# Attention on one core: both key halves of the weighted sums in one burst, and the merge of heads in two parts at two steps

### Which function is being tuned?

```python
# layer 0
h = h + _L0_attn_ref(_layernorm(h), ...)   # q, k normalised per head
    logits = einsum('bhsd,bhtd->bhst', q, k) / sqrt(Dh)
    att = softmax(logits, axis=-1)
    out = einsum('bhst,bhtd->bhsd', att, v)
h = h + _L0_ffn_ref(_layernorm(h), ...)    # silu(gate) * up
# layer 1
h = h + _L1_attn_ref(h, ...)               # with its own layernorm
    scores = clip(einsum('bhqd,bhkd->bhqk', Q, K) * scale, -10, 10)
    attn = softmax(scores, axis=-1)
    out = einsum('bhqk,bhkd->bhqd', attn, V)
h = h + _L1_ffn_ref(h, ...)                # gelu
```

### What does the change do?

The two key halves of a group are now issued together, 8 matmuls in one burst at step 4t + 4 + LAG, where there were 4 at that step and 4 two steps later. The sums are thus complete two steps earlier, and the far halves and the merge with its reciprocal move two steps earlier too (far halves at 9 + LAG, 17 + LAG, 25 + LAG; merge and reciprocal one step later). The shuffle and the multiplication (now `divide`) are issued one step after the reciprocal. No matmul, element or copy is added or removed. The tail calls behind the last tile of each layer are joined in the same way.

```diff
--- before.py
+++ after.py
@@ -797,31 +797,30 @@
                                   qs[par][hh][0:self.KX, c * JJ + jj, bb * S:(bb + 1) * S], start=True, stop=True)
                 m.then_inc(s["sc"], 1)
 
-            def weighted(self, pe, i, t, kt, bank_free=None):
+            def weighted(self, pe, i, t, bank_free=None):
                 s, par = self.s, i % 2
                 bb, c, hh = t // 4, t // 2 % 2, t % 2
-                if kt == 0:
-                    pe.wait_ge(s["ex"], NS * i + 4 * t + 4 if self.first else 8 * i + t + 1)
-                    if t % 4 == 0:
-                        pe.wait_ge(s["vp"], 4 * i + 2 * bb + 2)
-                    if bank_free:
-                        pe.wait_ge(*bank_free)
-                    if hh == 0 and 4 * i + 2 * bb + c - 1 > 0:
-                        pe.wait_ge(s["nd"], 4 * i + 2 * bb + c - 1)
-                for jj in range(JJ):
-                    m = pe.matmul(self.avb[c][32 * jj:32 * jj + 32, hh * S:(hh + 1) * S], vp[par][:, bb, kt, c * JJ + jj, hh, :],
-                                  pr[:, t % PR, jj, kt * S:(kt + 1) * S], start=(hh == 0 and kt == 0), stop=(kt == 1),
-                                  skip_group_check=True)
-                if kt == 1:
-                    m.then_inc(s["av"], 1)
+                pe.wait_ge(s["ex"], NS * i + 4 * t + 4 if self.first else 8 * i + t + 1)
+                if t % 4 == 0:
+                    pe.wait_ge(s["vp"], 4 * i + 2 * bb + 2)
+                if bank_free:
+                    pe.wait_ge(*bank_free)
+                if hh == 0 and 4 * i + 2 * bb + c - 1 > 0:
+                    pe.wait_ge(s["nd"], 4 * i + 2 * bb + c - 1)
+                for kt in range(2):
+                    for jj in range(JJ):
+                        m = pe.matmul(self.avb[c][32 * jj:32 * jj + 32, hh * S:(hh + 1) * S], vp[par][:, bb, kt, c * JJ + jj, hh, :],
+                                      pr[:, t % PR, jj, kt * S:(kt + 1) * S], start=(hh == 0 and kt == 0), stop=(kt == 1),
+                                      skip_group_check=True)
+                m.then_inc(s["av"], 1)
 
             def weighted_at(self, pe, i, g, bank_free=None):
 
                 t, q = divmod(g - 4 - self.LAG, 4)
                 if t < 0:
                     i, t = i - 1, 8 + t
-                if i >= 0 and q % 2 == 0:
-                    self.weighted(pe, i, t, q // 2, bank_free)
+                if i >= 0 and q == 0:
+                    self.weighted(pe, i, t, bank_free)
 
             def project(self, pe, l, k):
                 s = self.s
@@ -1001,6 +1000,10 @@
                                        scalar=half_lo[:, 0:1], in1=far[:, c, :, :], op0=ALU.mult, op1=ALU.add).then_inc(s["nd"], 1)
                 v.wait_ge(s["nd"], 4 * i + n + 1)
                 v.reciprocal(rden[:, c, :], nd[:, c, 1, :]).then_inc(s["rd"], 1)
+
+            def divide(self, v, i, n):
+                s = self.s
+                bb, c = n // 2, n % 2
                 v.wait_ge(s["rd"], 4 * i + n + 1)
                 v.stream_shuffle(rown[:, c, :], rden[:, c, :], [(x + DH) % 32 for x in range(32)]).then_inc(s["rown"], 1)
                 v.wait_ge(s["rown"], 4 * i + n + 1)
@@ -1122,10 +1125,10 @@
                 a, b, l = i + 2, i + 1, i - 1
                 has_a, has_b, w = a < NT, b < NT, self.when(i)
                 self.exponentials(act, i, g)
-                if i and g == 3 + self.LAG:
+                if i and g == 1 + self.LAG:
                     self.far_halves(act, l, 3)
-                if g in (11 + self.LAG, 19 + self.LAG, 27 + self.LAG):
-                    self.far_halves(act, i, (g - 11 - self.LAG) // 8)
+                if g in (9 + self.LAG, 17 + self.LAG, 25 + self.LAG):
+                    self.far_halves(act, i, (g - 9 - self.LAG) // 8)
                 if has_a and g == w["QK"]:
                     for k in range(4):
                         self.copy_qk(act, a, k)
@@ -1157,12 +1160,16 @@
                         self.split_maxima(v, 0, 1)
                 if self.first and g == 6:
                     self.copy_maxima(v, i, 1)
-                if i and g == 4 + self.LAG:
+                if i and g == 2 + self.LAG:
                     self.normalise(v, l, 3)
+                if i and g == 3 + self.LAG:
+                    self.divide(v, l, 3)
                 if i and g in (13, 14):
                     self.update(v, l, g - 13)
-                if g in (12 + self.LAG, 20 + self.LAG, 28 + self.LAG):
-                    self.normalise(v, i, (g - 12 - self.LAG) // 8)
+                if g in (10 + self.LAG, 18 + self.LAG, 26 + self.LAG):
+                    self.normalise(v, i, (g - 10 - self.LAG) // 8)
+                if g in (11 + self.LAG, 19 + self.LAG, 27 + self.LAG):
+                    self.divide(v, i, (g - 11 - self.LAG) // 8)
                 if self.first and has_b and g == 19:
                     self.split_maxima(v, b, 0)
                 if i and g == self.MEAN + 1:
@@ -1624,13 +1631,11 @@
                         if 1 <= i <= 5 and g in (17, 29) and (i, g) != (5, 29):
                             ffn0.pe_turn(pe, 2 * (i - 1) + g // 29)
 
-                att0.weighted_at(pe, LAST, NS)
                 for i in range(NT):
                     for m in range(K0):
                         ffn0.pe_slot(pe, i, m)
                         if i == 0 and m == 0:
                             att0.weighted_at(pe, LAST, NS + 2)
-                            att0.weighted_at(pe, LAST, NS + 4)
                             att0.norm_back(pe, LAST - 1)
                         if i == 0 and m in (3, 4):
                             att0.project(pe, LAST, m - 3)
@@ -1679,13 +1684,11 @@
                         if 3 <= i <= 6 and g in (18, 24):
                             ffn1.pe_turn(pe, 2 * (i - 3) + g // 24)
 
-                att1.weighted_at(pe, LAST, NS + 1)
                 for i in range(NT):
                     for m in range(K1):
                         ffn1.pe_slot(pe, i, m)
                         if i == 0 and m == 0:
                             att1.weighted_at(pe, LAST, NS + 3)
-                            att1.weighted_at(pe, LAST, NS + 5)
                             att1.norm_back(pe, LAST - 1)
                         if i == 0 and m in (5, 6):
                             att1.project(pe, LAST, m - 5)
@@ -1807,6 +1810,7 @@
                         ffn0.dve_slot(v, i, m)
                         if (i, m) == (0, 0):
                             att0.normalise(v, LAST, 3)
+                            att0.divide(v, LAST, 3)
                             att0.ln.dve_scale(v, LAST - 1)
                         if i == 0 and m in (4, 5):
                             att0.update(v, LAST, m - 4)
@@ -1862,6 +1866,7 @@
                         ffn1.dve_slot(v, i, m)
                         if (i, m) == (0, 0):
                             att1.normalise(v, LAST, 3)
+                            att1.divide(v, LAST, 3)
                             att1.ln.dve_scale(v, LAST - 1)
                         if (i, m) == (0, 7):
                             att1.update(v, LAST, 0)
```

### What did one profiled run look like?

How to read it: one execution, slowest core, us unless ns; L and a number is a source line. 1 busy time by engine, 2 the same in 40 slices (tenths; PEclk the granted TensorE clock), 3 DMA queues, 4 the chain that set the end, 5 groups by cost and what they waited for, 6 DMA issues and landing times.

```text
span 1000.9 us, 19173 instructions
## 1 busy us (share of the span) xinstructions
PE 789.7 (79%) x6984; PEld 478.9 (48%) x6984; DVE 691.6 (69%) x1536; ACT 503.5 (50%) x1066; POOL 396.3 (40%) x625
## 2 busy tenths in 40 slices
PE   0665668898788888877778898587898788988896
PEld 0443234554554555543445565254454455445564
DVE  7856455766768668574467687968878878885443
ACT  1212343556565565545334464466676765555554
POOL 9400531345365443321344456222333333235553
PEclk9987587799999999867899899788978997579998
DMA  8000243034031240300000014523552234000111
GB/s 229 1 0 1 95 81 56 20 51 111 2 70 43 28 70 2 69 2 2 1 1 2 1 43 85 120 55 59 78 82 48 49 68 55 1 2 14 28 28 41
DMA packets 65342, 44.91 MB, mean 45 GB/s; under 512 B 10368, under 2 KB 63936, under 8 KB 65248
## 3 DMA queue, kind: packets, MB, share of 16 engines
q1 hardware_dynamic: 65248, 43.68, 21.7%
HBM read 30.05 MB, written 13.43 MB: 43 GB/s over the span
## 4 chain that ended last, share of the span: by engine, by line
PE 36%; DVE 26%; issue 11%; ACT 7%; POOL 6%; SPq 1%; DMA 1%; POOLq 0%; DVEq 0%; ACTq 0%
DVE rden L1003 6%; PE bank L812 6%; PE bank L796 5%; POOL r L1580 5%; PE bank L721 4%; DVE pr L992 4%; PE bank L1278 4%; PE bank L755 3%; DVE nd L1000 3%; PE bank L833 3%; PE bank L775 3%; PE bank L1293 2%; DVE rown L1005 2%; PE bank L243 2%; DVE mx L966 1%
## 5 line engine op out<-in xcount | busy, mean ns | idle before, releaser
L796 PE MATMUL bank<-qs,ks 114*128 114x164 f16 (+1 forms) x1024 | 160.1, 260 | 29.9 <-ACT pr L888 17.8
L812 PE MATMUL bank<-pr,vp 82*32 82x164 f32 x2048 | 143.4, 358 | 11.3 <-ACT pr L891 11.2
L966 DVE TENSOR_REDUCE mx<-bank 82x3 f32<-82x492 f32 (+1 forms) x192 | 113.2, 605 | 50.6 <-PE bank L755 49.4
L888 ACT ACTIVATE pr<-bank 82x328 f32<-82x328 f32 x256 | 106.0, 436 | 60.9 <-PE bank L796 58.4
L992 DVE TENSOR_SCALAR pr<-bank 82x328 f32<-82x328 f32 x256 | 112.8, 486 | 33.7 <-PE bank L796 33.5
L796 PEld LDWEIGHTS bank<-qs,ks 114*128 114x128 f16 (+1 forms) x1024 | 85.1, 105 | 104.9 <-ACT pr L888 32.0
L1042 POOL TENSOR_TENSOR ol<-on,oh 128x164 f16<-128x164 f32 x64 | 31.7, 496 | 210.1 <-ACT oh L925 210.1
L891 ACT ACTIVATE pr<-pr 82x1312 f32<-82x1312 f32 x64 | 82.9, 1295 | 41.5 <-DVE pr L992 41.0
L755 PE MATMUL bank<-ks,qs 112*128 112x164 f16 x512 | 73.3, 251 | 18.0 <-DVE mx L966 16.6
L1003 DVE RECIPROCAL rden<-nd 128x164 f32<-128x164 f32 x64 | 75.4, 1178 | 2.2
L1036 POOL TENSOR_TENSOR qkl<-qc,qkh 128x328 f16<-128x328 f32 x64 | 51.9, 813 | 61.3 <-ACT qkh L879 60.3
(11 more groups left out here) (236 smaller groups left out, 1696.9 us busy)
## 6 DMA issues: line engine op xcount, KB each, us to landing
qs<-bounce SPq DMA_DIRECT2D x112, 82.0 KB, 3.2
ks<-bounce SPq DMA_DIRECT2D x112, 82.0 KB, 3.9
bounce<-qkh SPq DMA_DIRECT2D x32, 164.0 KB, 2.3
bounce<-qkl SPq DMA_DIRECT2D x32, 164.0 KB, 2.8
out<-r SPq DMA_DIRECT2D x8, 320.0 KB
tx<-in_txt SPq DMA_DIRECT2D x4, 512.0 KB, 5.9
r<-in_L_ffn_w SPq DMA_DIRECT2D x2, 1024.0 KB, 7.7
xs<-in_x SPq DMA_DIRECT2D x3, 576.0 KB, 7.7
```

The source lines that it names most:

```text
L796: m = pe.matmul(self.expb[g % self.ER][:, kt * S:(kt + 1) * S], ks_flat[par][0:self.KX, k0:k0 + P], qs[par][hh][0:self.KX, c * JJ + jj, bb ...
L812: m = pe.matmul(self.avb[c][32 * jj:32 * jj + 32, hh * S:(hh + 1) * S], vp[par][:, bb, kt, c * JJ + jj, hh, :], pr[:, t % PR, jj, kt * S:( ...
L888: act.activation(pr[:, t % PR, jj, :], self.expb[g % self.ER][0:SH, 0:T], ACT.Exp, scale=DH ** -0.5).then_inc(s["ex"], 1)
L966: v.tensor_reduce(mx[:, bb, qt, 8 * hh + p0:8 * hh + p0 + n], self.maxb[u % 2][0:SH, 0:n * S].rearrange("p (h k) -> p h k", h=n), AX.X, AL ...
```

### What were the times without the change?

| | before |
|---|---|
| time, median of 3 runs | 1005.4 us (1004.49 to 1007.35) |
| profiled execution, its own time | 1002.75 us |
| its span | 1000.9 us |
| busy: TensorE (PE) | 789.7 us, 79% |
| busy: VectorE (DVE) | 691.6 us, 69% |
| busy: ScalarE (ACT) | 503.5 us, 50% |
| chain that ended last | PE 36%, DVE 26%, issue 11%, ACT 7%, POOL 6% |
| L812, weighted sums | 2048 records, 143.4 us |
| L796, scores | 1024 records, 160.1 us |
| L1003, reciprocal | 64 records, 75.4 us, 1178 ns each |

### Did it help?

Run time went up by 4.8%.

The changed kernel takes 1053.0 us (median of 4 runs, 1050.7 to 1054.2) against 1004.9 us for the kernel before on the same chip; the ratio is 1.048 with a 95% interval of 1.0455 to 1.0503. The profiled execution took 1054.2 us, its span is 1052.4 us. The loss (48 us by the medians, 51.5 us between the two profiled spans) lies in the two attention stages. Here a layer's stage runs from the start of its first exponential or clip to the start of its last. (So taken, the attention of layer 0 lasts to 475.5 us of the span before, later than the 440 us said ahead, and that of layer 1 starts at 623.4 us.) What lies between the stages took 148.0 us before and 147.8 us after, and what follows the second took 109.8 us in both.

A forecast was written before the change was run, and what follows sets the result against it. Neither TensorE nor VectorE alone was taken to bound the attention, but small waits passing between these two and ScalarE. Terms: 7 + 3 - 1 = 9 us saved, so 996 us, range 984 to 1007 us.

The forecast's parts named there:

- 7 us gained by the burst: TensorE's queue in attention: one joined burst saves 0.14 us for each of 128 groups, 18 us, some 7 us reaching the end.
- 3 us by the division one step later: VectorE's merges: a maximum or clip slips in behind the reciprocal, helping perhaps a third of 64 merges, 3 us.
- 1 us lost to starving engines: Attention: ScalarE and VectorE starve behind the longer burst, costing 1 us.
- the strongest way to the other side: Attention: halves do not overlap, the 0.84 us burst delays scores, clip or exponential idles; some 1013 us; chance of slower 0.16.

### Why was the prediction wrong?

The prediction was 996 us, 9 us faster. Measured: 1053.0 us, 48 us slower.

**The main cause, which the prediction did not consider at all, is where the moved merge lands in layer 1: inside the clips of a group.** The change moves the merge of heads two steps earlier. The sum of the prediction (7 us gained by the burst, 3 us by the division one step later, 1 us lost to starving engines) has no term for this move; it was put at nothing, without a reason.

A group's exponential can start only after its fourth clip. Before, the merge followed the fourth clip at its step, so that VectorE merged (2.4 us) while ScalarE took the 1.30 us exponential. Moved two steps earlier, the merge stands between the second and the third clip. It also cannot start before the far halves, and these stand on ScalarE behind the exponential of the group before. In one such place of the changed kernel the exponential starts at 825.44 us, the far halves at 827.12, the merge at 827.82 after 1.61 us of waiting for them, the third clip at 829.51 and the next exponential at 831.00: one loop through ScalarE and VectorE without overlap, 5.56 us long. The weighted sums are no part of it: in the whole changed kernel ScalarE waited for them once before far halves, for 0.8 us. The merge itself waited for far halves at 11 of the 32 merges of layer 1 (12.7 us in all); at the others only its own time stands before the clips.

The exponentials' wait for clips rose from 41.0 to 115.8 us. It rose only where a merge now stands among the clips: the idle time of ScalarE before the exponentials of these groups, every second one, was 102.2 us after 14.5, and before the others 14.2 us after 27.0. The test by a run: exchanging only the merge with the clip of its own step, in layer 1 of the kernel with the burst alone, took 1061.4 us instead of 1012.5. That exchange lengthened layer 1's stage by 50.6 us; moving the merge by two steps without splitting it lengthened it by 51.6 us.

The Trainium skill, "TensorE: Matmul & The Clock Gate", section "Architectural detail: the array is 16× 32×32, not 1× 128×128", says that ScalarE and VectorE run their queues strictly in order. By that rule, the trace agrees: the scores of the clip at 829.51 us were done by 825.77 us, and VectorE stood idle for 1.61 us before the merge of 827.82 us, yet the clip came only behind the merge and its reciprocal.

**The burst's own saving was right in size, and wrong in what it is worth.** Forecast: 0.84 us for two half bursts, 0.70 us for one whole. Measured: 0.69 us in the burst of 826.79 us, and 0.70 us for most bursts at the full clock. But of the 7 us that were to reach the end nothing did: with the burst alone the kernel took 1012.5 us, 9 us more than before. With the burst alone TensorE was busy for 16.8 us less in layer 1 (203.5 after 220.3), at a granted clock of 0.85 instead of 0.82, which is part of that saving; but the stage shrank by only 3.1 us, and TensorE's idle time there rose from 47.3 to 61.0 us. The prediction let about 40% of the saving in both layers reach the end. In layer 0 the sign was wrong: with the burst alone its stage took 328.8 us after 314.5, with TensorE's busy time unchanged (263.2 after 264.0) and the clock at 0.88 instead of 0.91. All of that growth is idle time of TensorE, where the prediction had set 1 us against the longer burst. TensorE's waits there grew: in tiles 1 to 5 (the first is tile 0), for maxima 10.5 us after 7.6, for copies of the projections 9.4 after 6.5, for the scaled queries 7.2 after 4.9. So the strongest way to the other side that the prediction named, a longer burst that lets the other engines idle, exists; alone it gave 1012.5 us, near the 1013 us named for it (its 0.1 us in each of 128 groups would come to 12.8 us, and so to 1018 us, if all of it reached the end). But its stated mechanism (no overlap of the halves) is not what happened, and it is a fifth of the loss.

**The split's gain was not there.** The prediction gave 3 us for a maximum or clip slipping in behind the reciprocal. With the split alone the kernel took 1008.2 us against 1003.2 (ratio 1.0053, 1.0035 to 1.007). The wait for maxima in layer 0 did fall from 7.6 to 3.1 us, but the scores' wait for the exponential rose from 7.1 to 12.0 us, and layer 0's stage grew by 9.0 us, with TensorE busy for 9.6 us more at a clock of 0.89 after 0.91; the cause of that was not tried. The split did soften the early merge: burst and early merge without it took 1082.7 us, with it 1053.0 us.

**What of the loss belongs to what.** By runs: burst and split at the old steps 1016.6 us, and the early merge on top 1053.0 us. So some 35 of the 48 us are the early merge (36.4 us between these medians, 34.7 by the two ratios, 1.048 and 1.0133). By the stages of the traces it is all in layer 1 (265.8 us without, 305.0 us with it), while layer 0 stays the same (330.5 and 328.9 us). In layer 0 the exponential reads the scores without a clip, so no merge can stand among a group's clips. There the moved merge does stand ahead of work that TensorE waits for: its projection L832 waited 8.0 us for the layer norm's scaling (2.1 before) and the scaled queries' matmuls L740 waited 8.4 us for the copy of the maxima. With the split no net loss came of it; without the split layer 0 was 21 us longer than with the burst alone (349.9 and 328.8 us). That these waits are the reason was read from the traces, and not tried by itself. Nor is it settled by a run why the longer burst costs layer 0 14 us; the grown waits above name places, not the cause.

**The clock.** The span's mean granted clock fell from 0.876 to 0.846. In layer 0, tiles 2 to 5 ran wholly at full clock (2.4 GHz) before; after, parts of each ran at half (1.2 GHz). In tile 5 the clock fell at 397.6 and at 411.3 us, soon after TensorE had waited 2.00 us for the layer norm's scaling (until 396.65) and 1.77 us for the copy of the maxima (until 411.14); the burst at 397.73 then took 1.32 us instead of 0.77. The Trainium skill, "TensorE: Matmul & The Clock Gate", section "Part 1: The HAM clock gate (the "warmup" mystery)", describes a clock that is throttled by default and released by TensorE's activity. By that description, the trace agrees, in that both falls follow a stretch in which TensorE stood still. In layer 0 this is part of the loss, as TensorE's busy time rose by 9.8 us although the bursts are shorter. In layer 1 the clock comes on top of the waits. Against the kernel before, TensorE's busy time did not grow there (217.9 us after 220.3). But against the burst alone, with the same matmuls, it grew by 14.4 us (217.9 after 203.5) at a granted clock of 0.79 instead of 0.85, and with the exchange of merge and clip by 21.5 us (225.0) at 0.76. How much of the stage's growth this lower clock makes, and how much the waits alone, no run separates.

### What carries over to other kernels?

When work is moved on an in-order queue, look first at what then stands between it and the instruction that another engine waits for: here the place of a 2.4 us merge before or behind one 0.49 us clip was worth 49 us of 1012. A piece of work that waits for another engine's last result belongs behind the last instruction that feeds that engine's next one, so that both run side by side. Starting an operation earlier is no gain where nobody waits for its result, and a saving on an engine that waits for others is worth a fraction of itself: in layer 1, 3.1 us of stage for 16.8 us of TensorE's busy time, and in layer 0 the stage even grew by 14.3 us.

### What did the runs show of the hardware that was not expected?

Two rounds of four concurrent float32 matmuls (82 rows, 32 columns each, 164 moving columns) took 0.69 us in one burst at full clock, from the first start to the start of the next matmul, against 0.42 us for one round. The second round thus adds 0.27 us and not 0.42. An estimate from these two times: 0.27 us for a round and 0.15 us for the change back to full-width matmuls, which now comes once instead of twice; the one that is left still shows 0.26 us of idle weight loading. At half the clock (1.2 GHz) the burst took 1.25 us and the single round 0.71 us.
